# Placing recurrence steps one at a time, and four small moves around them, in an eight-core transformer kernel

## The chip, the cores and the metric

The kernel runs on the eight cores of one Trainium2 chip. Each core takes two of the sixteen sequences and runs the same program; the cores exchange nothing. The metric is the device time of the slowest core, in microseconds (us). A core has a matrix engine (TensorE, PE in the views, with its weight loads PEld), a vector engine (VectorE, DVE), a scalar engine (ScalarE, ACT), a general engine (GpSimd, POOL) and an engine that here only issues DMAs (SP). Each engine runs its instructions in the order in which they are written; they meet at semaphores.

## The reference, cut to what matters

Six blocks act on `x` of shape (16, 256, 128), each behind a layer norm and a residual sum:

```python
x = x + 0.5 * ffn(norm(x))          # two linear maps folded into one
x = x + mixer(norm(x))              # recurrence, then normed attention over 16 heads
x = x + 0.5 * ffn(norm(x))
x = x + 0.5 * moe(norm(x))          # attention, 8 heads, 8 experts per head, top 1
x = x + gla(norm(x))                # gated recurrence, 16 heads of 8
x = x + 0.5 * moe(norm(x))
```

Both recurrences are a scan over 256 steps:

```python
S = decay_t * S + k_t[:, None] * v_t[None, :]     # 8 x 8 states in each of 16 heads
o_t = einsum(q_t, S)
```

A moe block takes the values of every expert, `x @ value_experts[e]`, keeps for each row and head those of the expert with the largest gate, weighs them by a causal softmax, and applies the output matrix of the chosen expert.

## The kernel before, in words

A core holds its two sequences, A and B (n = 0 and 1), as 256 rows in two tiles of 128. The mixer and the first two feed-forward blocks of both come first, until about 78 us. Then four **runs** follow (`moe_tensor`, `moe_scalar`, `moe_vector`): run 0 is the first moe block of A, run 1 that of B, run 2 and 3 the second moe blocks of A and B. The rest of the mixer of B lies in run 0, the gated recurrence (gla) of A in run 1, that of B in run 2; nothing lies in run 3.

A run has a **head** and an **out stage**. In the head, PE makes the scores of 8 heads and 16 blocks of expert values (`expert_values`, L1126 to L1128, three matmuls into one of two PSUM banks), and DVE reduces the scores (`largest`, L1305) and copies the chosen values out of each block (`select`, L1293). `expert_values(j)` waits until select j-2 is done (`s.selected`). From block 8 on, PE turns one head's probabilities (`turn_probs`, L1152) ahead of each block. Then `weigh` (L1165) multiplies probabilities and values; it waits for 15 selects, and before its second step for all 16. The out stage then runs 16 steps on PE (`expert_outputs`, L1179), each on a tile that DVE has masked (L1339); DVE first scales the weighed values (L1331).

The order beside a run is written out by hand. A stage is a generator with a tuple of points; `beside.until(point)` runs every part of it whose point has been reached. Point 0 is the run's start, 1 to 8 follow selects and expert blocks 0 to 7, 9 to 16 follow blocks 8 to 15, 17 follows `weigh`, 18 to 33 follow the 16 output steps. The gla stage has one tuple for each engine (`GLA_AT`).

The gla on DVE (`gla_vector`): low parts of the values (`value_low`, L444), four chunks of one outer product (L463, 128x512, reads PSUM) and two scans (L476, 128x256, all operands in SBUF), then a reduction (L1515), a root and the gating. The **query product** (`query_states`, L485, 128x1024, SBUF) multiplies four scanned states by the queries; there are two halves, both on POOL in the gla. `sum_states` (L495) adds a half up on PE. The sums go by ACT back to PE (turned, L1420), to the reduction on DVE, and by POOL (gating, L1498) to PE once more (turned, L1425; out, L1430).

The mixer of A at the start (`mixer_front_*`, n = 0) has the same recurrence: its first query product is on POOL, its second on DVE. Between its steps PE runs **fillers** (`keep_clock`, L191): matmuls of zeros, whose results nobody reads. Behind the mixers, PE makes the queries and keys of run 0, turns the second sequence's queries and keys (L607), and issues the first scores of B's attention (L802) at point 44, ahead of run 0.

## Time and profile before

| | |
|---|---|
| time, median of 3 runs | 285.51 us (284.92 to 285.63) |
| time of the profiled execution | 285.16 us |
| span of its slowest core (core 3) | 283.4 us |
| spans of the eight cores | 280.8 to 283.4 us |
| busy: PE, DVE, ACT, POOL | 92%, 74%, 45%, 20% of the span |
| chain that ended last: PE, DVE, issue, ACT, POOL | 59%, 24%, 6%, 5%, 3% |
| DVE all_states L476 (scans) | 28.2 us in 32, mean 920 ns |
| POOL L485 (query products) | 14.2 us in 6, mean 2369 ns |
| PE L191 (fillers) | 39.4 us in 284 |

The time exceeds the slowest core's span by 1.76 us, which lies around the program. PE is busy through nearly the whole span, but a busy PE is partly fillers, and a matmul at a lower granted clock is busy for longer. So the table tells little by itself: one must look at which engine ends each stage. A row of the timeline below is: start in us from the span's start, busy us, engine, source line, operation, tiles, number of instructions merged; in brackets the idle time ahead of the first and the engine that ended it.

### The profile page before, as it was taken

To read this page: it belongs to the slowest core of one execution; us is meant where nothing else is said; L and a number is where in the kernel's file an instruction comes from. 1 tells how busy PE (TensorE), PEld (TensorE's weight loads), DVE (VectorE), ACT (ScalarE), POOL (GpSimd) and SP (SyncE) were. 2 spreads that over 40 slices of the span, in tenths; PEclk is the share of its full clock that TensorE was granted. 3 is DMA by queue.
4 is the path that set the end of the run, shared out by engine and by line. 5 is a ranking of instruction groups with operands and counts; after the bars stand their busy time and mean duration, and the time that the engine had idled before them with its cause. 6 is when DMAs were issued, how large, how long until landed. Compare 5 with 4: busy or idle time off the path is not lost.

```text
span 283.4 us, 5184 instructions; the slowest of 8 cores (280.8 to 283.4 us)
## 1 busy us (share of the span) xinstructions
PE 260.3 (92%) x1942; PEld 198.8 (70%) x1942; DVE 210.0 (74%) x522; ACT 126.3 (45%) x360; POOL 56.4 (20%) x55
## 2 busy tenths in 40 slices
PE   8889989999989999999986998999869989999996
PEld 6577775457855567988664687886646879767795
DVE  2659779938776448867789777686996876797773
ACT  2154466831678962032793420427835113387000
POOL 4403034993100002110013313100134121000000
PEclk9799999999999999999999799999997999999999
DMA  6996000000009230000750100007511000084100
GB/s 159 321 340 217 2 0 0 3 0 2 0 11 220 76 75 0 2 0 2 164 139 33 45 0 2 0 8 166 130 26 54 0 2 0 24 197 127 53 0 19
DMA packets 7561, 18.57 MB, mean 66 GB/s; under 512 B 1072, under 2 KB 4592, under 8 KB 7280
## 3 DMA queue, kind: packets, MB, share of 16 engines
q1 hardware_dynamic: 7536, 18.24, 24.4%
q8 instruction: 15, 0.25, 0.4%
q14 instruction: 10, 0.08, 0.1%
HBM read 17.81 MB, written 0.43 MB: 64 GB/s over the span
## 4 chain that ended last, share of the span: by engine, by line
PE 59%; DVE 24%; issue 6%; ACT 5%; POOL 3%; DMA 1%; POOLq 0%; DVEq 0%; ACTq 0%
PE bank L1179 15%; PE bank L1126 5%; PE bank L191 4%; PE bank L1127 4%; PE bank L1128 4%; DVE all_states L476 4%; DVE mixer_vaug L1293 4%; PE bank L818 3%; PE bank L1152 3%; PE bank L802 2%; DVE all_turned_place L1339 2%; PE bank L982 2%; PE bank L1165 2%; DVE all_stats L164 2%; PE bank L495 2%
## 5 line engine op out<-in xcount | busy, mean ns | idle before, releaser
L1293 DVE COPY_PREDICATED mixer_vaug<-moe_onehot,bank 128x512 f32<-128x512 uint32 x64 | 45.1, 728 | 17.1 <-PE bank L1128 16.9
L1179 PE MATMUL bank<-all_pack_moe_o,all_turned_place 128*128 128x128 f32 x352 | 44.7, 278 | 1.4 <-DVE all_turned_place L1339 0.8
L1179 PEld LDWEIGHTS bank<-all_pack_moe_o,all_turned_place 128*128 128x128 f32 x352 | 41.5, 192 | 3.4 <-DVE all_turned_place L1339 1.7
L191 PE MATMUL bank<-all_clock_rows 128*128 128x256 bf16 x284 | 39.4, 287 | 1.1 <-POOL all_clock_rows L239 1.1
L1126 PE MATMUL bank<-all_experts_high,moe_n_high 128*128 128x512 f32 x64 | 30.9, 483 | 7.6 <-DVE mixer_vaug L1293 7.5
L1339 DVE TENSOR_TENSOR all_turned_place<-moe_masks,mixer_probs 128x512 f32<-128x512 bf16 x44 | 31.5, 738 | 8.7 <-PE bank L1179 8.3
L191 PEld LDWEIGHTS bank<-all_clock_rows 128*128 128x128 bf16 x284 | 27.6, 103 | 9.9 <-issue 3.3
L1233 ACT ACTIVATE all_turned_place<-bank,moe_top_gate 128x256 f32<-128x256 f32 x64 | 23.4, 417 | 21.9 <-PE bank L1152 21.7
L1224 ACT ACTIVATE mixer_probs<-mixer_probs,moe_minus_max 128x128 f32<-128x128 f32 x64 | 28.3, 443 | 5.1 <-DVE moe_minus_max L1305 5.0
L476 DVE TENSOR_TENSOR_SCAN all_states<-all_decay,all_states 128x256 f32<-128x256 f32 x32 | 28.2, 920 | 0.5
L1127 PE MATMUL bank<-all_low_moe_v,moe_n_high 128*128 128x512 f32 x64 | 25.9, 405 | 0.0
L1128 PE MATMUL bank<-all_experts_high,moe_n_low 128*128 128x512 f32 x64 | 25.9, 405 | 0.0
L174 POOL TENSOR_TENSOR all_rstd<-all_var_eps,all_minus_half 128x2 f32<-128x2 f32 x12 | 9.5, 791 | 82.5 <-DVE all_var_eps L169 82.4
L1305 DVE CUSTOM_DVE_ANT_0 mixer_probs<-bank,all_pack_moe_masks 128x128 f32<-128x128 f32 x64 | 19.0, 353 | 4.9 <-PE bank L1111 4.5
L1126 PEld LDWEIGHTS bank<-all_experts_high,moe_n_high 128*128 128x128 f32 x64 | 12.5, 195 | 14.4 <-DVE mixer_vaug L1293 11.2
L1179 PE MATMUL bank<-all_pack_moe_o,moe_picked 128*128 128x128 f32 x160 | 21.7, 278 | 0.7 <-DVE moe_picked L1339 0.7
L485 POOL TENSOR_TENSOR all_prod<-all_states,all_qT 128x1024 f32<-128x1024 f32 x6 | 14.2, 2369 | 36.6 <-DVE all_states L476 36.6
L1179 PEld LDWEIGHTS bank<-all_pack_moe_o,moe_picked 128*128 128x128 f32 x160 | 19.5, 192 | 1.2 <-DVE moe_picked L1339 1.2
L1152 PE MATMUL bank<-all_pack_ffn,mixer_probs 128*128 128x128 f32 x96 | 17.0, 288 | 0.0
L1152 PEld LDWEIGHTS bank<-all_pack_ffn,mixer_probs 128*128 128x128 f32 x96 | 12.1, 147 | 5.5 <-issue 2.4
L1339 DVE TENSOR_TENSOR moe_picked<-moe_masks,mixer_probs 128x512 f32<-128x512 bf16 x20 | 13.8, 688 | 2.6 <-PE bank L1179 2.3
L1128 PEld LDWEIGHTS bank<-all_experts_high,moe_n_low 128*128 128x128 f32 x64 | 12.5, 195 | 2.9
(212 smaller groups left out, 433.9 us busy)
## 6 DMA issues: line engine op xcount, KB each, us to landing
moe_masks<-masks_out SPq DMA_DIRECT2D x32, 256.0 KB, 6.1
all_pack_moe_v<-in_moe_v SPq DMA_DIRECT2D x1, 2048.0 KB, 16.1
all_pack_moe_o<-in_moe_o SPq DMA_DIRECT2D x1, 2048.0 KB, 22.2
moe_coefs<-coefs_out SPq DMA_DIRECT2D x16, 128.0 KB, 3.2
all_pack_mix_back<-in_mix_back SPq DMA_DIRECT2D x1, 640.0 KB, 8.9
all_pack_moe_front<-in_moe_front SPq DMA_DIRECT2D x1, 608.0 KB, 10.4
all_pack_mix_front<-in_mix_front SPq DMA_DIRECT2D x1, 581.5 KB, 7.8
all_pack_gla<-in_gla SPq DMA_DIRECT2D x1, 520.5 KB, 22.6
```

Of the source, the lines that this page charges most:

```text
L191: pe.matmul(k.bank[bank][:, T:2 * T], k.clock_rows[:, 0:P], k.clock_rows[:], start=fresh, stop=True, skip_group_check=True)
L476: dve.tensor_tensor_scan(s.M[:, e, :], s.decay[:, n, :], s.kv[:, e, :], 0.0, ALU.mult, ALU.add).then_inc(s.scan_done, 1)
L1126: pe.matmul(out, high, k.experts_high[:, e, :], start=True, stop=False)
L1127: pe.matmul(out, high, k.experts_low[:, e, :], start=False, stop=False)
L1128: pe.matmul(out, low, k.experts_high[:, e, :], start=False, stop=True).then_inc(s.experts_ready, 1)
L1152: ins = pe.transpose(s_banks[h % 2][:, b * P:(b + 1) * P], s.probs[:, h, b * P:(b + 1) * P], w["ident"])
L1179: ins = pe.matmul(acc[:, t * C:(t + 1) * C], s.picked[g % 3][:, j, t * P:(t + 1) * P], w["moe_o"][:, p, e + j, :], start=(g == 0 and j == ...
L1224: ins = act.activation(s.probs[:, h, at], s.probs[:, h, at], ACT.Exp, scale=-1.0, bias=s.minus_max[:, h, t:t + 1], accum_out=s.sums[:, t * ...
L1233: ins = act.activation(s.probsT[:, h, at], s_banks[h % 2][:, at], ACT.Copy, scale=s.top_gate[:, t * EH + h:t * EH + h + 1])
L1293: dve.copy_predicated(s.values[:, t, :, :], s.onehot[:, t, :, e:e + 1].bitcast(U32).broadcast_to([P, EH, EK]), e_banks[j % 2][:, :].rearra ...
L1305: ins = dve.tensor_tensor_reduce(s.probs[:, h, at], s_banks[h % 3][:, at], k.w["mask_rows"][:, at], -1.0, -MASKED, ALU.add, ALU.min, s.min ...
L1339: dve.tensor_tensor(s.picked[g % 3], s.masks[:, p, e:e + 2, :], s.oT[:, p, :].unsqueeze(1).broadcast_to([P, 2, T]), ALU.mult).then_inc(s.p ...
```

## The change

1. `GLA_AT`, `gla_vector`: in runs 1 and 2 each outer product and each scan has a point of its own (before: one outer product and two scans together at 7, 9, 10 and 12). `value_low` moves from 4.5, behind the scores, to 6, behind selects 4 and 5.
2. The second query product of the gla moves from POOL to DVE, to point 16, behind the last select.
3. On PE `sum_states` of the second half moves from 16, ahead of `weigh`, to 17, behind it; the turning of the sums from 17 to 18, behind the first output step. Two spreads of values move by one or two points, the gate projection by one.
4. Mixer of A: the first query product moves from POOL to DVE, behind the second chunk of the scan.
5. Fillers of the mixer of A: 22 to 12 ahead of the first transposes, 30 to 28 ahead of the second sum, 5 to 4 ahead of the query and key rows, 40 to 46 ahead of the turning.
6. The first two steps of B's attention on PE move from point 44 to 99.5, that is to the start of run 0, and block 0 of run 0's expert values moves ahead of them (before: behind the first scores of run 0).

```diff
-GLA_AT = {"tensor": (2.5, 4, 4.5, 6.5, 8, 9, 10, 11, 13, 16, 17, 22, 23), "scalar": (2, 3, 4, 4, 4, 5, 17, 17, 20, 20, 27),
-          "pool": (0, 4, 12, 12, 17, 17, 21), "vector": (0, 0.5, 4.5, 7, 9, 10, 12, 20, 22, 25)}
+GLA_AT = {"tensor": (2.5, 4, 4.5, 6.5, 8, 10, 12, 12, 13, 17, 18, 22, 23), "scalar": (2, 3, 4, 4, 4, 5, 17, 17, 20, 20, 27),
+          "pool": (0, 4, 12, 17, 17, 21), "vector": (0, 0.5, 6, 7, 7, 8, 9, 10, 10, 11, 12, 13, 13, 14, 15, 16, 20, 22, 25)}
...
-B_ATTENTION_AT = {"tensor": (44, 44, 101, 101, 103, 103, 105, 105, 107, 107, 109, 109, 110, 110, 111, 111, 112, 112, 113, 113),
+B_ATTENTION_AT = {"tensor": (99.5, 99.5, 101, 101, 103, 103, 105, 105, 107, 107, 109, 109, 110, 110, 111, 111, 112, 112, 113, 113),
...
-def outer_and_scan(dve, s, v_bank, v_bias, n, chunk):
+def outer(dve, s, v_bank, v_bias, n, chunk):
...
+def scan(dve, s, n, e):
+
+    if e == 0:
         dve.wait_ge(s.decay_ready, n + 1)
-
-    if n and chunk % 2 == 0:
-        dve.wait_ge(s.prod_ready[chunk // 2], n)
-    for e in (2 * chunk, 2 * chunk + 1):
-        dve.wait_ge(s.kv_done, of(n, e + 1, D))
-        dve.tensor_tensor_scan(s.M[:, e, :], s.decay[:, n, :], s.kv[:, e, :], 0.0, ALU.mult, ALU.add).then_inc(s.scan_done, 1)
+    if n and e % (D // 2) == 0:
+        dve.wait_ge(s.prod_ready[e // (D // 2)], n)
+    dve.wait_ge(s.kv_done, of(n, e + 1, D))
+    dve.tensor_tensor_scan(s.M[:, e, :], s.decay[:, n, :], s.kv[:, e, :], 0.0, ALU.mult, ALU.add).then_inc(s.scan_done, 1)
+
+def outer_and_scan(dve, s, v_bank, v_bias, n, chunk):
+
+    outer(dve, s, v_bank, v_bias, n, chunk)
+    scan(dve, s, n, 2 * chunk)
+    scan(dve, s, n, 2 * chunk + 1)
...
-    keep_clock(pe, k, (1, 7)[n], (22, 12)[n], fresh=True)
+    keep_clock(pe, k, (1, 7)[n], (12, 12)[n], fresh=True)
...
-            keep_clock(pe, k, PROJ_BANKS[0], 30)
+            keep_clock(pe, k, PROJ_BANKS[0], 28)
...
-        keep_clock(pe, k, 7, 5, fresh=True)
+        keep_clock(pe, k, 7, 4, fresh=True)
...
-        keep_clock(pe, k, 1, 40)
+        keep_clock(pe, k, 1, 46)
...
     ln_power(pool, k, s, 1, 1)
-    query_states(pool, s, 0, 0)
     pool.wait_ge(s.parts_ready, 1)
...
         outer_and_scan(dve, s, k.bank[V_BANKS[n][chunk]], k.w["mix_bv"], n, chunk)
+        if n == 0 and chunk == 1:
+            query_states(dve, s, n, 0)
...
+    if r == 0:
+        pe.wait_ge(s.k_ready, 2)
+        expert_values(0)
     beside.until(AT_START)
...
         if p == 0:
-            if r == 0:
-                expert_values(0)
             turn_masks()
...
     query_states(pool, s, n, 0)
     yield at[3]
-    query_states(pool, s, n, 1)
-    yield at[4]
...
     for chunk in range(D // 2):
-        yield at[3 + chunk]
-        outer_and_scan(dve, s, k.bank[GLA_V_BANKS[chunk]], None, n, chunk)
-    yield at[7]
+        yield at[3 + 3 * chunk]
+        outer(dve, s, k.bank[GLA_V_BANKS[chunk]], None, n, chunk)
+        for e in (2 * chunk, 2 * chunk + 1):
+            yield at[4 + chunk + e]
+            scan(dve, s, n, e)
+    yield at[15]
+    query_states(dve, s, n, 1)
+    yield at[16]
```

## Rows read from the trace of the kernel before

**Rows 1.** The view of all cores: span and mean granted clock of TensorE.

```profile
core 3: 283.4 us, clock 0.982
core 5: 280.8 us, clock 0.994
```

**Rows 2.** Timeline of DVE on core 3, run 1, from the low parts to the gating.

```profile
142.36 0.69 DVE L444 TENSOR_TENSOR all_v_parts<-bank,all_v_parts 64x512 fp32r<-64x512 f32 x1 [1.12 <-ACT all_v_parts L437]
...
145.44 0.73 DVE L1293 COPY_PREDICATED mixer_vaug<-moe_onehot,bank 128x512 f32<-128x512 uint32 x1
...
146.86 1.27 DVE L476 TENSOR_TENSOR_SCAN all_states<-all_decay,all_states 128x256 f32<-128x256 f32 x2
...
152.12 0.68 DVE L463 TENSOR_TENSOR all_states<-bank,all_kT 128x512 f32<-128x512 f32 x1
152.83 2.35 DVE L476 TENSOR_TENSOR_SCAN all_states<-all_decay,all_states 128x256 f32<-128x256 f32 x2
...
158.21 0.71 DVE L1293 COPY_PREDICATED mixer_vaug<-moe_onehot,bank 128x512 f32<-128x512 uint32 x1
...
162.24 0.74 DVE L1293 COPY_PREDICATED mixer_vaug<-moe_onehot,bank 128x512 f32<-128x512 uint32 x1 [0.29 <-PE bank L1128]
164.34 0.69 DVE L1331 TENSOR_TENSOR mixer_probs<-bank,moe_coefs 128x512 f32<-128x512 f32 x1 [1.36 <-PE bank L1165]
...
167.60 0.58 DVE L1515 TENSOR_REDUCE gla_ms<-mixer_qk_sq 128x32 f32<-128x256 f32 x1
```

**Rows 3.** Timeline of POOL on core 3, run 1: the first query product.

```profile
151.69 2.37 POOL L485 TENSOR_TENSOR all_prod<-all_states,all_qT 128x1024 f32<-128x1024 f32 x1 [7.79 <-DVE all_states L476]
```

**Rows 4.** Timeline of PE on core 3, run 1, from block 12 on.

```profile
155.86 0.50 PE L1126 MATMUL bank<-all_experts_high,moe_n_high 128*128 128x512 f32 x1 [2.29 <-DVE mixer_vaug L1293]
...
162.13 0.64 PE L495 MATMUL bank<-all_prod,all_pack_mix_back 128*32 128x256 f32 x8
...
162.70 2.82 PE L1165 MATMUL bank<-all_turned_place,mixer_vaug 128*64 128x256 f32 x32
...
165.90 2.02 PE L1179 MATMUL bank<-all_pack_moe_o,all_turned_place 128*128 128x128 f32 x16
...
171.84 0.44 PE L1425 MATMUL bank<-all_pack_ffn,mixer_oT 128*128 128x128 f32 x2 [0.74 <-POOL mixer_oT L1498]
```

**Rows 5.** Windows: stretch, us, busy us of PE, PEld, DVE, ACT, POOL, granted clock (PEclk), DMA; core 3.

```profile
159.00:161.00 2.00, 2.00 (x7) 1.52 (x6) 0.74 (x1) 0.73 (x2) 1.74 (x1) 0.51 0.00 0
```

**Rows 6.** Timeline of DVE on core 5, run 1.

```profile
142.21 0.69 DVE L444 TENSOR_TENSOR all_v_parts<-bank,all_v_parts 64x512 fp32r<-64x512 f32 x1 [1.12 <-ACT all_v_parts L437]
...
162.97 0.69 DVE L1331 TENSOR_TENSOR mixer_probs<-bank,moe_coefs 128x512 f32<-128x512 f32 x1 [1.36 <-PE bank L1165]
```

**Rows 7.** Timeline at the start of the mixer of A: core 3 (three rows), then core 0.

```profile
11.41 3.92 PE L191 MATMUL bank<-all_clock_rows 128*128 128x256 bf16 x22
...
13.10 0.86 DVE L183 TENSOR_SCALAR all_norm<-all_x,all_mean_var,all_rstd 128x128 f32<-128x128 f32 x2 [0.48 <-POOL all_rstd L174]
...
15.17 0.38 PE L198 MATMUL bank<-all_pack_ffn,all_norm 128*128 128x128 f32 x2
...
13.26 0.44 PE L198 MATMUL bank<-all_pack_ffn,all_norm 128*128 128x128 f32 x2 [0.35 <-DVE all_norm L183]
```

**Rows 8.** Timeline of core 3, the later steps of the mixer of A.

```profile
25.09 2.88 DVE L476 TENSOR_TENSOR_SCAN all_states<-all_decay,all_states 128x256 f32<-128x256 f32 x2
...
29.94 1.23 DVE L485 TENSOR_TENSOR all_prod<-all_states,all_qT 128x1024 f32<-128x1024 f32 x1
...
39.69 2.13 PE L607 MATMUL bank<-all_pack_ffn,mixer_parts 128*128 128x128 f32 x16 [1.01 <-DVE mixer_parts L762]
```

**Rows 9.** Timeline of PE on core 3, the start of run 0.

```profile
78.81 0.50 PE L802 MATMUL bank<-mixer_second_turned 32*128 32x256 f32 x4 [0.83 <-ACT mixer_second_turned L688]
...
80.10 0.50 PE L1126 MATMUL bank<-all_experts_high,moe_n_high 128*128 128x512 f32 x1
...
80.89 0.38 PE L1136 MATMUL bank<-all_pack_ffn,moe_onehot 128*64 128x128 f32 x2
```

More of the change, by code:

```diff
@@ L468, in outer_and_scan @@
                                      s.kT[:, n, :], ALU.add, ALU.mult).then_inc(s.kv_done, 1)
-    if chunk == 0:
+def scan(dve, s, n, e):
+    if e == 0:
         dve.wait_ge(s.decay_ready, n + 1)
-    if n and chunk % 2 == 0:
-        dve.wait_ge(s.prod_ready[chunk // 2], n)
-    for e in (2 * chunk, 2 * chunk + 1):
-        dve.wait_ge(s.kv_done, of(n, e + 1, D))
-        dve.tensor_tensor_scan(s.M[:, e, :], s.decay[:, n, :], s.kv[:, e, :], 0.0, ALU.mult, ALU.add).then_inc(s.scan_done, 1)
+    if n and e % (D // 2) == 0:
[6 more added lines that the diff above has]
+    scan(dve, s, n, 2 * chunk + 1)
 def query_states(eng, s, n, half):
@@ L1490, in gla_pool @@
                        k.w["gnorm"].unsqueeze(1).broadcast_to([P, TILES, C]), ALU.mult).then_inc(s.gate_ready, 1)
-    yield at[5]
+    yield at[4]
     pool.wait_ge(s.sigmoid_ready, n + 1)
@@ L1494, in gla_pool @@
     pool.tensor_tensor(s.gate[:], s.gate[:], s.gate_exp[:], ALU.mult).then_inc(s.gate_ready, 1)
-    yield at[6]
+    yield at[5]
     pool.wait_ge(s.on_ready, n + 1)
@@ L1517, in gla_vector @@
     dve.tensor_scalar(s.ms[:], s.ms[:], 1.0 / D, RMS_EPS, ALU.mult, ALU.add).then_inc(s.z_ready, 1)
-    yield at[8]
+    yield at[17]
     refine_root(dve, chain, s, s.ms, n)
@@ L1521, in gla_vector @@
                       s.rs[:].rearrange("p (t h) -> p t h", h=H).unsqueeze(2).broadcast_to([P, TILES, D, H]), ALU.mult).then_inc(s.on_ready, 1)
-    yield at[9]
+    yield at[18]
     dve.wait_ge(s.out_ready, n + 1)
```

## The prediction, written before the changed kernel was run

> **What bounds the kernel now.** I read the view of all cores first. Core 3 needs 283.4 us and core 5 only 280.8, with the higher mean clock [rows 1]: what the slowest core loses is in part clock, so every term below needs a value for a core whose clock falls and one for a core whose clock holds. Then I went down the chain that ended last and read the timeline of each stage that the diff touches.
>
> In runs 1 and 2, which repeat each other, DVE ends the second half of the head. From 145.44 to 158.92 it runs without a pause [rows 2], while PE waits for a select, at worst 2.29 us at 155.86 [rows 4]. One pair of scans in that stretch takes 2.35 us where another takes 1.27 [rows 2]; the slow pair begins while POOL runs its query product, 151.69 to 154.06 [rows 3]. After PE's long pause the granted clock on core 3 is 0.51 in 159 to 161, the lower of its two levels (1.2 of 2.4 GHz) [rows 5]. So PE ends the rest of the head: the last select ends at 162.24 + 0.74 = 162.98. DVE then idles 1.36 us for the weighing [rows 2].
>
> Two places elsewhere end a wait. At the start of the mixer on core 3, 22 fillers at a low rate (3.92 us, 0.18 each) hold PE until 15.17, though the norm they cover is done at 13.10 + 0.86 = 13.96 [rows 7]. At the start of run 0 PE waits 0.83 us for ACT with block 0's matmuls still behind the scores [rows 9].
>
> **The head of runs 1 and 2.** Before, DVE runs from 145.44 to 158.92, 13.48 us, for selects 6 to 12, four outer products, eight scans and two small ones. After, the same stretch must also hold selects 13 to 15, because scans now stand between them: a select shows 0.71 and overlaps its neighbour by some 0.1, so 3 x 0.62 = 1.9. The contention of 2.35 - 1.27 = 1.08 goes, but not all of it: behind POOL's new start (scan 3's end) come a select, an outer product, a select and then scan 4. Those three take about 1.9 of POOL's 2.37 us [rows 2, 3], so scan 4 can stall by 0.5; I take 0.6, between 0 and 1.1. That selects and outer products aren't slowed I take from the outer product inside POOL's stretch: 0.68 at 152.12, where another 128x512 instruction takes 0.69 at 164.34 [rows 2]. Sum 13.48 - 1.08 + 1.9 + 0.6 = 14.9; a scan no longer waits for the outer product directly ahead of it in most places, so I take 14.7. `value_low` behind selects 4 and 5: they can fill part of its 1.12 us idle [rows 2], but PE's first spread comes later; the start of the stretch moves by 0 to 0.7, I take 0.3. The last select then ends at 145.44 + 0.3 + 14.7 = 160.4, **2.5 us earlier on core 3**. On core 5 it ended at 162.97 - 1.36 = 161.61, on a clock 0.15 earlier [rows 2, 6]; there the gain is 161.76 - 160.44 = **1.3**. The difference, 1.2, is what a fall of the clock costs.
>
> Does PE keep up? A block's three matmuls take 0.79 (80.10 to 80.89) [rows 9]; with a turn I estimate 1.1, so 9 for eight blocks, and 2 for spreads, gate and first sum (a sum is 0.64 [rows 4]): under 14.7. So DVE ends the head, and PE's pauses shrink from one of 2.29 to several under about 1.
>
> **The second query product on DVE.** It takes 1.23 us there [rows 8] against 2.37 on POOL [rows 3]. It lies behind the last select and ahead of the scaling L1331, exactly where DVE idles 1.36 for the weighing [rows 2]: cost 0, and 1.2 in each run if the weighing came earlier. POOL's queue loses the product ahead of the gate steps, which idled there anyway.
>
> **The sum behind the weighing.** Its 0.64 us [rows 4] leave the place ahead of `weigh`, where the 2.5 above counts them already, and return between `weigh` and the first output step, where PE waits for DVE's first masked tile: last select to first output step was 165.90 - 162.98 = 2.92 [rows 2, 4] and stays about that: weighing less its first step 2.4, sum 0.6. What is late next is the gla's end. The sum was complete 3.1 us ahead of the first output step, now right with it; the turning follows one step later (1.0, half of the 2.02 for two), and I allow 0.8 for it and ACT's square, so DVE's reduction, before 1.7 behind the first output step (167.60 against 165.90), finds its input at about 1.8 [rows 2, 4]. Behind the reduction on DVE are the masked tiles, of which three are ready. PE already waits 0.74 for POOL's gating at 171.84 [rows 4], so the delay lands there: cost 0.1 to 0.4, I take 0.1 on core 3 and core 5 alike. Net for a run: 2.4 where the clock fell before, 1.2 where it held.
>
> **The mixer of A.** Twelve fillers at core 3's rate take 2.1 us and end near 13.6, before the norm: the transposes start at about 14.0 instead of 15.17, **1.15 earlier on core 3**, and ACT and DVE behind them move with it, since ACT and DVE only wait there. On core 0 they started at 13.26 for the norm alone [rows 7]: gain 0 there. Below zero is possible: fewer fillers leave PE idle about 1.4 us ahead of matmuls on which the chain depends, and if the clock falls the chain's short PE steps cost up to 1.0 more (a filler took 0.18 on core 3, and 39.4 / 284 = 0.14 in the mean of all). I take no fall. The Trainium skill, TensorE: Matmul & The Clock Gate, Part 1, has it that the slow clock is the default and only activity releases it; by that the cut could cost the 1.0 on every core. No row here shows 12 fillers, and on core 3 the 22 did not prevent the low rate.
>
> The first query product on DVE adds 1.23 and takes away a slowing of 2.88 - 1.27 = 1.6 [rows 2, 8]: **0.37 earlier**. 28 fillers instead of 30 end 2 x 0.14 = 0.3 earlier, so that the earlier sum isn't held; four instead of five: 0 to 0.14, I take 0. Six more ahead of the turning add 6 x 0.14 = 0.8 inside PE's 1.01 idle [rows 8]: 0, and each us beyond it would cost in full.
>
> **The start of run 0.** Block 0 takes from 80.10 to 80.89 and moves into the 0.83 of waiting [rows 9]: the masks, the next scores and everything behind them on PE come **0.7 earlier** (bounds 0, if ACT's exponentials and not PE end that head, and 0.8). The wait for the keys (`k_ready`) now stands ahead of block 0, and B's first scores are queued behind it; ACT copies the keys before the turned queries for which PE idled anyway, so 0, and up to 0.8 if that order were the other way.
>
> **The sum.** Core 3: 1.15 + 0.37 + 0.7 + 2 x 2.4 = 7.0, span 276.4. Core 5, whose clock held in run 1: 0.37 + 0.7 + 2 x 1.2 = 3.5, or 4.6 if its start was late like core 3's, span 277.3 or 276.2 [rows 1]. That both arrive near one number is no accident: it is the kernel without falls of the clock. The profiled execution would be 285.16 - 7.0 = 278.1; it lies 0.35 below the median of 285.51. I set the median 0.35 higher, and 0.35 more since one of eight cores will still fall now and then (1.2 at a time). **Forecast: 278.8 us.**
>
> **Rivals.** (a) The clock still falls in both runs on the slowest core, because PE is now idle a little everywhere and about 1 us ahead of the weighing: 2 x 1.2 back, 281.0. For: core 3's mean clock of 0.982 [rows 1], and PE still pauses. Against: the fall came behind a pause of 2.29, and a pause that long is gone. (b) The cut fillers let the clock fall at 13 to 17 us on all cores: the start gains nothing on core 3 and loses 1.0 on the others; 278.8 + 1.2 = 280.0. (c) Slower: PE stays at the lower level through the whole second half of both heads. Then its 11 us there take 22, and the weighing to L1331 about 2: 24 us against 18.9 before (145.44 to 164.34) [rows 2], 5 lost a run and 10 in two, less the 2.2 gained in the mixer and run 0: 293. It decides where about 16 us of a head are at the lower level; what fell on core 3 cost 1.2. (d) The changes trade places: DVE's contention moves to the single scans (1.1 a run) and the sum's delay stalls the out stage by 1 us in each: 278.8 + 3.5 = 282.3. (e) The head's gain is real but something fixed, a transfer or the out stage, waits anyway: 284.7 to 286. Against it: PE's pause of 2.29 and DVE's of 1.36 are each put down to the other of the two [rows 2, 4], none to a transfer.
>
> **How the numbers follow.** Forecast 0.52 (277.4 to 279.9), (a) 0.19, (b) 0.12, (d) 0.06, (e) 0.03, (c) 0.03, better than 277.4 0.05. The range reaches from 276.9, no fall on any core and scan 4 unslowed, to 281.6, (a) with a little of (b). A run of this kernel can be told from no change at about 0.3%, 0.9 us. Faster (all but (c) and (e)): 0.94; same (e): 0.03; slower (c): 0.03.
>
> **What would show it.** Right: runs 1 and 2 with PE's waits for DVE under 1.2 us each, clock 1.00 in both heads, last select to L1331 still about 1.3 us with the query product in it, scans near 0.64 except one; transposes of the mixer waiting for the norm; L1126 of block 0 ahead of L802 with no idle. Wrong: a granted clock of 0.5 at 13 to 17 us or ahead of the weighing; DVE idle in the head for PE; L1425 waiting over 1.2 us for POOL; a wait of PE for the added six fillers.

## The result and the profile after

The changed kernel takes **278.79 us** (median of 4 runs, 278.2 to 279.21) where the kernel before takes 285.22 (284.8 to 285.63) beside it. The ratio is 0.9776, with a 95% interval of 0.9759 to 0.9794. The profiled execution took 278.85 us, 277.1 of it the span of its slowest core, so that 1.75 lie around the span, as before. The forecast was 278.8.

The view of all cores comes first, as in [rows 1]:

```profile
core 0: 277.1 us, clock 0.999
...
core 3: 276.0 us, clock 1.000
```

All eight spans lie between 275.8 and 277.1 us, and no mean clock is under 0.999. In [rows 1] the slowest core stood at 0.982.

The stretch of run 1 that VectorE ended, here on core 0, answers to [rows 2]:

```profile
144.46 0.75 DVE L1304 COPY_PREDICATED mixer_vaug<-moe_onehot,bank 128x512 f32<-128x512 uint32 x1
...
149.84 1.27 DVE L478 TENSOR_TENSOR_SCAN all_states<-all_decay,all_states 128x256 f32<-128x256 f32 x2
...
151.62 0.68 DVE L463 TENSOR_TENSOR all_states<-bank,all_kT 128x512 f32<-128x512 f32 x1
152.21 0.73 DVE L1304 COPY_PREDICATED mixer_vaug<-moe_onehot,bank 128x512 f32<-128x512 uint32 x1
152.84 1.28 DVE L478 TENSOR_TENSOR_SCAN all_states<-all_decay,all_states 128x256 f32<-128x256 f32 x1
...
154.64 0.68 DVE L478 TENSOR_TENSOR_SCAN all_states<-all_decay,all_states 128x256 f32<-128x256 f32 x1
...
158.22 0.70 DVE L1304 COPY_PREDICATED mixer_vaug<-moe_onehot,bank 128x512 f32<-128x512 uint32 x1
158.81 1.32 DVE L494 TENSOR_TENSOR all_prod<-all_states,all_qT 128x1024 f32<-128x1024 f32 x1
160.18 0.69 DVE L1342 TENSOR_TENSOR mixer_probs<-bank,moe_coefs 128x512 f32<-128x512 f32 x1
160.91 1.29 DVE L1350 TENSOR_TENSOR all_turned_place<-moe_masks,mixer_probs 128x512 f32<-128x512 bf16 x2
...
163.70 0.59 DVE L1529 TENSOR_REDUCE gla_ms<-mixer_qk_sq 128x32 f32<-128x256 f32 x1 [0.16 <-ACT mixer_qk_sq L1481]
```

From select 6 (144.46) to the end of the last select (158.22 + 0.70 = 158.92) it takes 14.46 us. One scan, number 4, takes 1.28 us where the others take 0.68. The query product runs in 158.81 to 160.13, and the scaling starts 1.26 after the last select; before it was 1.36 without a product in it.

POOL's first query product on the same core, as in [rows 3], and what TensorE waited for between 144 and 160 us (the waits by engine: total, times, longest), beside its steps behind the weighing, as in [rows 4]:

```profile
151.19 2.38 POOL L494 TENSOR_TENSOR all_prod<-all_states,all_qT 128x1024 f32<-128x1024 f32 x1 [8.71 <-DVE all_states L478]
```

```profile
PE bank L504 <- POOL all_prod L494: 1.0, 1, 1.0
PE bank L1175 <- DVE mixer_vaug L1304: 0.8, 2, 0.5
PE bank L1136 <- DVE mixer_vaug L1304: 0.5, 1, 0.5
```

```profile
161.30 0.64 PE L504 MATMUL bank<-all_prod,all_pack_mix_back 128*32 128x256 f32 x8
161.87 1.16 PE L1189 MATMUL bank<-all_pack_moe_o,all_turned_place 128*128 128x128 f32 x8
...
167.94 0.44 PE L1436 MATMUL bank<-all_pack_ffn,mixer_oT 128*128 128x128 f32 x2 [0.74 <-POOL mixer_oT L1507]
```

The pause of 2.29 us in [rows 4] is gone; the longest wait that is left is 1.0, for POOL. The sum stands between the weighing and the first output step, as forecast. The wait for the gating is still 0.74. The windows of core 0 (stretch, us, busy us of TensorE, granted clock, DMA share, GB/s) show the higher level where [rows 5] showed 0.51:

```profile
157.00:159.00 2.00, 1.24 (x9) 1.00 0.03 8
159.00:161.00 2.00, 2.00 (x26) 1.00 0.00 0
```

The start of the mixer on core 3, as in [rows 7], TensorE and then VectorE:

```profile
10.65 1.47 PE L191 MATMUL bank<-all_clock_rows 128*128 128x256 bf16 x12
13.56 0.44 PE L198 MATMUL bank<-all_pack_ffn,all_norm 128*128 128x128 f32 x2 [1.44 <-DVE all_norm L183]
```

```profile
12.64 0.86 DVE L183 TENSOR_SCALAR all_norm<-all_x,all_mean_var,all_rstd 128x128 f32<-128x128 f32 x2 [0.48 <-POOL all_rstd L174]
```

TensorE now waits 1.44 us for the norm and starts the transposes at 13.56, directly behind it (12.64 + 0.86 = 13.50). The start of run 0 on core 0, as in [rows 9], TensorE and then ScalarE:

```profile
76.85 0.47 PE L1136 MATMUL bank<-all_experts_high,moe_n_high 128*128 128x512 f32 x1
...
77.93 0.50 PE L812 MATMUL bank<-mixer_second_turned 32*128 32x256 f32 x4
...
79.76 0.50 PE L812 MATMUL bank<-mixer_second_turned 32*128 32x256 f32 x4
```

```profile
78.44 1.27 ACT L872 ACTIVATE all_states<-bank,all_exp_shift 128x512 f32<-128x512 f32 x2 [1.14 <-PE bank L812]
```

Block 0 (L1136) lies ahead of B's first scores (L812). From the first scores to the second it is now 79.76 - 77.93 = 1.83 us; on core 0 of the kernel before it was 2.39. The second scores start 0.05 after ScalarE's exponentials of the first ones (78.44 + 1.27 = 79.71).

**Where the time went, stage by stage.** The length of a run is read from one update of x to the next (L1344 before, L1355 after). Core 3: run 1 from 55.77 to 53.29, run 2 from 55.78 to 53.36. Core 5, where no clock fell: 54.55 to 53.29 and 54.63 to 53.40. Run 3, which the diff leaves alone, stays at 37.0. From the first matmul of the stage ahead of the mixer (L354) to the mixer's second-half sum, called the front below, core 3 went from 21.12 to 19.69 and core 0 from 20.03 to 19.69. From B's first scores to the first scaling of run 0, core 0 went from 31.60 to 31.04, core 3 from 31.59 to 31.02. Core 3 so gains 2.48 + 2.42 + 1.43 + 0.57 = 6.9 in the stages; its span fell by 7.4.

### The profile page after: what moved, and what is told of

Read it like the earlier page. It is cut to its first block, busy times and chain, and to the rows that moved or that the text cites. A ratio compares the mean times of both kernels' runs of the same rounds, so it can differ in the third digit from the quotient of the medians.

```text
span 277.1 us, 5170 instructions; the slowest of 8 cores (275.8 to 277.1 us)
## 1 busy us (share of the span) xinstructions
PE 256.1 (92%) x1935; PEld 195.5 (71%) x1935; DVE 210.6 (76%) x525; ACT 127.0 (46%) x360; POOL 50.6 (18%) x52
## 4 chain that ended last, share of the span: by engine, by line
PE 60%; DVE 24%; issue 7%; ACT 5%; POOL 3%; POOLq 0%; DVEq 0%; ACTq 0%
PE bank L1189 16%; PE bank L191 5%; DVE mixer_vaug L1304 4%; PE bank L1136 4%; DVE all_states L478 4%; PE bank L828 3%; PE bank L1138 3%; PE bank L1137 3%; PE bank L812 2%; PE bank L1175 2%; PE bank L1162 2%; PE bank L992 2%; DVE all_stats L164 1%; PE bank L1121 1%; PE bank L616 1%
## 5 line engine op out<-in xcount | busy, mean ns | idle before, releaser
L191 PE MATMUL bank<-all_clock_rows 128*128 128x256 bf16 x277 | 38.8, 288 | 1.1 <-POOL all_clock_rows L239 1.1
L191 PEld LDWEIGHTS bank<-all_clock_rows 128*128 128x128 bf16 x277 | 26.8, 103 | 10.0 <-issue 3.3
L1136 PE MATMUL bank<-all_experts_high,moe_n_high 128*128 128x512 f32 x64 | 30.0, 469 | 1.5 <-DVE mixer_vaug L1304 1.1
L478 DVE TENSOR_TENSOR_SCAN all_states<-all_decay,all_states 128x256 f32<-128x256 f32 x32 | 26.2, 843 | 0.2
L1138 PE MATMUL bank<-all_experts_high,moe_n_low 128*128 128x512 f32 x64 | 25.3, 395 | 0.0
L1137 PE MATMUL bank<-all_low_moe_v,moe_n_high 128*128 128x512 f32 x64 | 25.0, 391 | 0.0
L1136 PEld LDWEIGHTS bank<-all_experts_high,moe_n_high 128*128 128x128 f32 x64 | 12.0, 188 | 7.2 <-DVE mixer_vaug L1304 4.6
L1162 PE MATMUL bank<-all_pack_ffn,mixer_probs 128*128 128x128 f32 x96 | 16.1, 276 | 0.0
L1162 PEld LDWEIGHTS bank<-all_pack_ffn,mixer_probs 128*128 128x128 f32 x96 | 11.5, 140 | 5.0 <-issue 1.6
L1175 PE MATMUL bank<-all_turned_place,mixer_vaug 128*64 128x256 f32 (+1 forms) x128 | 11.9, 331 | 1.7 <-DVE mixer_vaug L1304 1.5
```

Source lines behind the costliest of these rows:

```text
L191: pe.matmul(k.bank[bank][:, T:2 * T], k.clock_rows[:, 0:P], k.clock_rows[:], start=fresh, stop=True, skip_group_check=True)
L478: dve.tensor_tensor_scan(s.M[:, e, :], s.decay[:, n, :], s.kv[:, e, :], 0.0, ALU.mult, ALU.add).then_inc(s.scan_done, 1)
L1136: pe.matmul(out, high, k.experts_high[:, e, :], start=True, stop=False)
L1137: pe.matmul(out, high, k.experts_low[:, e, :], start=False, stop=False)
L1138: pe.matmul(out, low, k.experts_high[:, e, :], start=False, stop=True).then_inc(s.experts_ready, 1)
L1162: ins = pe.transpose(s_banks[h % 2][:, b * P:(b + 1) * P], s.probs[:, h, b * P:(b + 1) * P], w["ident"])
```

## The experiments

The theory was that the terms of the prediction add; the rivals say which of them is worth nothing, or worth more. A comparison has an interval of some 0.2% to 0.4% (0.5 to 1 us), so small effects are read from the stages of the traces, which agree to a few hundredths on all cores whose clock holds. In the edits, `GLA_AT tensor` and `"vector"` stand for those entries of the dictionary.

### Runs 1 and 2 as before, the rest as changed

```diff
-GLA_AT tensor (2.5, 4, 4.5, 6.5, 8, 10, 12, 12, 13, 17, 18, 22, 23)
+GLA_AT tensor (2.5, 4, 4.5, 6.5, 8, 9, 10, 11, 13, 16, 17, 22, 23)
-    "vector": (0, 0.5, 6, 7, 7, 8, 9, 10, 10, 11, 12, 13, 13, 14, 15, 16, 20, 22, 25)
+    "vector": (0, 0.5, 4.5, 7, 7, 7, 9, 9, 9, 10, 10, 10, 12, 12, 12, 16, 20, 22, 25)
     query_states(pool, s, n, 0)
+    query_states(pool, s, n, 1)
...
-    query_states(dve, s, n, 1)
```

> Runs 1 and 2 as in the kernel before (outer products and scans together, second query product on POOL, sum ahead of the weighing); the front, the first query product and expert block 0 as changed. Theory, the terms add as in the prediction: a run gets 2.4 us longer on a core whose clock falls in the head and 1.2 on one whose clock holds; the slowest core sets the time, so 278.8 + 4.8 = 283.6, and the run's length from one update of x to the next is back at 55.7 on a core with a granted clock near 0.5 in its head. Rival, the gain of the runs was only idle time moved about, and what counted was the front: within 1 us of 278.8.

Measured: 285.26 us, ratio to the kernel before 1.0 (0.9985 to 1.0015). The rival falls: with runs 1 and 2 as before, nothing of the gain is left in the time. But the theory's 283.6 is 1.7 short, although the front (19.69 us) and run 0 (31.0) keep their gain on all cores. The traces say why. On cores 0 and 5, without a fall, the runs take 54.5 and 54.9 us, so the layout alone gives 1.25 and 1.5 (expected 1.2); in run 2, TensorE stands 0.24 us for POOL's second product, which it does not on core 5 before (54.63 us). On cores 6 and 7 run 1 takes 55.75, 1.2 more. On cores 1 to 4 it takes 56.9, 2.4 more: there the clock was low about twice as long. The windows of core 1:

```profile
154.00:156.00 2.00, 1.61 (x7) 0.50 0.62 173
156.00:158.00 2.00, 2.00 (x13) 0.50 0.07 23
158.00:160.00 2.00, 2.00 (x7) 0.50 0.00 0
160.00:162.00 2.00, 2.00 (x13) 0.84 0.00 0
```

Before, on core 3, one stretch of 2 us (158 to 160) stood wholly at the lower level, with partly low ones ahead of it (0.88) and behind it (0.76); here it is three in a row. So in this layout a fall costs 1.2 or 2.4, and the slowest of eight cores shows the costlier case. Core 1 is then 56.97 + 55.78 - 53.28 - 53.40 = 6.1 longer in the two runs than the changed kernel, close to the 6.5 between the medians.

### Only TensorE's pause filled, in the kernel before

```diff
         turn_probs(h)
+        if r in (1, 2) and h == 4:
+            pe.wait_ge(s.coefsT_ready, r + 1)
+            keep_clock(pe, k, 2, 14, fresh=True)
         expert_values(EH + h)
```

> The kernel before with nothing moved; 14 filler matmuls (some 1.8 us) are put in TensorE's pause of 2.29 us ahead of expert block 12 in runs 1 and 2. Theory, a clock that falls behind that pause costs 1.2 us a run on the cores where it falls and nothing on the others, so the slowest core comes to the others' time: 285.2 - 2.4 = 282.8, and the spread between the cores' spans shrinks from 2.6 to under 1. Rival, the fall of the clock is hidden behind VectorE and the core's loss has other causes: 285.2 within 0.5, or more where the fillers delay block 12.

Measured: 282.73 us, ratio 0.991 (0.9891 to 0.9928), expected 282.8. Nothing is moved and nothing is saved; the fillers only stand in the pause (TensorE, core 4):

```profile
152.25 1.69 PE L191 MATMUL bank<-all_clock_rows 128*128 128x256 bf16 x14
154.71 0.50 PE L1126 MATMUL bank<-all_experts_high,moe_n_high 128*128 128x512 f32 x1 [0.76 <-DVE mixer_vaug L1296]
```

The idle time ahead of block 12 went from 2.29 to 0.76, every core's mean clock is 0.999 or 1.000, and the runs take 54.5 and 54.6 us on all eight. The spread of the spans fell from 2.6 to 1.6 us, not to under 1: the two slowest, cores 4 and 5, wait 2.1 us for a transfer of coefficients in run 3, which takes 38.2 and 37.8 us there and 37.0 to 37.2 elsewhere, and the cores start up to about 1 us apart. This shows the price of the falls by themselves: **2.5 us** of the time. The clock was not a by-product of a slow core, it made it slow.

### Outer product and two scans together again

```diff
-GLA_AT tensor (2.5, 4, 4.5, 6.5, 8, 10, 12, 12, 13, 17, 18, 22, 23)
+GLA_AT tensor (2.5, 4, 4.5, 6.5, 8, 9, 10, 11, 13, 17, 18, 22, 23)
-    "vector": (0, 0.5, 6, 7, 7, 8, 9, 10, 10, 11, 12, 13, 13, 14, 15, 16, 20, 22, 25)
+    "vector": (0, 0.5, 4.5, 7, 7, 7, 9, 9, 9, 10, 10, 10, 12, 12, 12, 16, 20, 22, 25)
```

> The changed kernel, but each outer product of runs 1 and 2 again with its two scans directly behind it, at the old points; the second query product stays on VectorE and the sum behind the weighing. Theory, single placement is what carries the gain, by taking away PE's pause of 2.3 us with the fall of the clock behind it, and the slow pair of scans: only the 0.64 us of the sum per run is kept of the runs' gain, 283.6 - 1.3 = 282.3. Rival, moving the second product and the sum is what carries it: 279 to 280.

Measured: 285.54 us, ratio 1.0018 (1.0004 to 1.0031). The pause and the slow pair of scans are back (VectorE, then TensorE, core 3):

```profile
150.61 2.36 DVE L478 TENSOR_TENSOR_SCAN all_states<-all_decay,all_states 128x256 f32<-128x256 f32 x2
```

```profile
153.64 0.50 PE L1136 MATMUL bank<-all_experts_high,moe_n_high 128*128 128x512 f32 x1 [2.28 <-DVE mixer_vaug L1304]
```

Runs without a fall take 54.9 and 55.0 us (core 3's run 1, core 1's run 2), 0.3 to 0.4 more than the same runs on core 5 before. So the second product on VectorE and the sum behind the weighing gain nothing in the old layout; they cost a little, and the expected 0.64 a run isn't there. The last select ends no earlier (29.66 us into the run on core 3, 29.69 on core 5 before): in the kernel before, the sum of 162.13 to 162.77 ran beside the last select, 162.24 to 162.98 [rows 2, 4], for which the weighing waits anyway. Behind the scaling the runs are 0.5 longer (23.96 and 24.05 us for 23.50): on core 3, POOL's first gate step (159.59) takes 1.53 us beside VectorE's product, and the two masked tiles that then meet its second one (161.50) take 1.63. Without single placement, then, nothing of the runs' gain is left; with it, they gain 54.9 - 53.3 = 1.6 where the clock holds, and the falls. What single placement gives without the other two edits no run shows.

### Second query product on POOL again

```diff
     query_states(pool, s, n, 0)
     yield at[3]
+    query_states(pool, s, n, 1)
...
-    query_states(dve, s, n, 1)
```

> The changed kernel, but the second query product of runs 1 and 2 on POOL again, ahead of the gate steps, the sum still behind the weighing. Theory, it is off the path either way, as it lay in VectorE's idle 1.3 us ahead of the scaling: on POOL it takes 2.4 us from the last scan's end, 158.3 to 160.7, ends before the sum needs it, and the gate steps behind it end 3 us before they are needed: 278.8 within 0.4. Rival, POOL's product slows VectorE's last select and the scaling, or its gate steps come late for the output: 0.5 to 1 per run, 279.8 to 280.8.

Measured: 279.58 us, ratio 0.9806 (0.9788 to 0.9824), 0.8 more than the changed kernel; the runs take 53.85 and 53.65, 0.57 and 0.25 more. That lies between the two expectations. The head is not longer (last select to scaling 1.26 here too); all of it lies behind the scaling, where POOL's gate steps now run while VectorE makes masked tiles (POOL, then VectorE, core 3):

```profile
158.13 2.37 POOL L494 TENSOR_TENSOR all_prod<-all_states,all_qT 128x1024 f32<-128x1024 f32 x1 [4.82 <-DVE all_states L478]
160.46 0.65 POOL L1499 TENSOR_TENSOR mixer_qk<-mixer_qk,all_pack_gla 128x256 f32<-128x256 f32 x1
161.25 0.99 POOL L1504 TENSOR_TENSOR mixer_qk<-mixer_qk 128x256 f32<-128x256 f32 x1
```

```profile
160.66 2.12 DVE L1350 TENSOR_TENSOR all_turned_place<-moe_masks,mixer_probs 128x512 f32<-128x512 bf16 x2
```

Two masked tiles take 2.12 us where 1.29 is usual (160.91 on core 0 after). So the place on VectorE does not merely cost 0, it is worth 0.8 in the two runs.

### Sum ahead of the weighing

```diff
-GLA_AT tensor (2.5, 4, 4.5, 6.5, 8, 10, 12, 12, 13, 17, 18, 22, 23)
+GLA_AT tensor (2.5, 4, 4.5, 6.5, 8, 10, 12, 12, 13, 16, 17, 22, 23)
```

> The changed kernel with the second-half sum of runs 1 and 2 again ahead of the weighing, the product that it needs still on VectorE behind the last select. Theory, the weighing is then queued on TensorE behind the product's 1.3 us and the sum's 0.64, so the scaling comes 1.9 later; the 0.6 that the sum takes behind the weighing comes back at most in part: 1.3 to 1.9 per run, 281.4 to 282.6 with the clock at its higher level, more where the new pause lets it fall. Rival, the outputs wait for another engine anyway and the place of the sum is worth under 0.3 per run: 278.8 to 279.4.

Measured: 285.11 us, ratio 1.0011 (1.0002 to 1.002). On cores 2, 4 and 7, without a fall, the runs take 55.2 and 55.3 us, 1.9 more each, the upper end of the expectation; the time is above the expected 281.4 to 282.6 by falls of the clock on the other cores. TensorE stands 2.62 us for the product, and VectorE 2.26 for the weighing (core 2):

```profile
158.84 0.64 PE L504 MATMUL bank<-all_prod,all_pack_mix_back 128*32 128x256 f32 x8 [2.62 <-DVE all_prod L494]
```

```profile
161.05 0.69 DVE L1342 TENSOR_TENSOR mixer_probs<-bank,moe_coefs 128x512 f32<-128x512 f32 x1 [2.26 <-PE bank L1175]
```

On the other five cores the clock falls behind that new pause in one run or both, as the window of core 1 shows, and where it does a run takes 56.4 to 56.9, 1.1 to 1.6 more than without:

```profile
160.00:162.00 2.00, 2.00 (x16) 0.50 0.00 0
```

Once the product is on VectorE, the sum has to stand behind the weighing; the two edits are one.

### Three small terms undone

22 fillers:

```diff
-    keep_clock(pe, k, (1, 7)[n], (12, 12)[n], fresh=True)
+    keep_clock(pe, k, (1, 7)[n], (22, 12)[n], fresh=True)
```

> The changed kernel with 22 fillers again at the start of the mixer of A instead of 12. Theory, they only hold TensorE where they run at the lower clock level (3.9 to 4.2 us for 22): there the transposes come 1.15 us later, elsewhere not at all, since 22 at the higher level take 2.6 us and end before the norm. The slowest core sets the time, and not every execution has such a core: 278.8 to 279.9, nearer the first. Rival, fewer fillers have a price in clock that more would take away: 278 or less, with every granted clock at 1.00.

Measured: 278.70 us, ratio 0.9787 (0.9769 to 0.9805). On all eight cores the 22 fillers took 2.56 us and ended before the norm (TensorE, core 0):

```profile
11.41 2.56 PE L191 MATMUL bank<-all_clock_rows 128*128 128x256 bf16 x22
14.32 0.44 PE L198 MATMUL bank<-all_pack_ffn,all_norm 128*128 128x128 f32 x2 [0.35 <-DVE all_norm L183]
```

No core of this profile was at the lower level there, so the term of 1.15 does not show, and in these executions the cut is worth nothing measurable. That the low rate can also meet 12 fillers shows core 1 of the kernel with the grouped scans:

```profile
11.34 2.77 PE L191 MATMUL bank<-all_clock_rows 128*128 128x256 bf16 x12
13.93 0.48 PE L198 MATMUL bank<-all_pack_ffn,all_norm 128*128 128x128 f32 x2
```

There 12 take 2.77 us (2.1 was estimated) and still end about with the norm, which is done at 13.88. The front takes 19.73 us on this core, against 19.69 where the clock holds.

First query product of the mixer on POOL again:

```diff
+    query_states(pool, s, 0, 0)
...
-        if n == 0 and chunk == 1:
-            query_states(dve, s, n, 0)
```

> The changed kernel with the first query product of the mixer of A on POOL again. Theory, POOL's product slows the pair of scans beside it by 1.6 us, more than the product's own 1.23 on VectorE: the second-half sum of the mixer comes 0.35 later, 279.15. Rival, the wait only moves, since fillers and the turning behind it are set by another engine: 278.8 within 0.2.

Measured: 279.22 us, ratio 0.9803 (0.9785 to 0.9821). From L354 to the second-half sum it takes 20.04 us on core 0, 0.35 more than after. POOL, then VectorE:

```profile
23.58 2.36 POOL L494 TENSOR_TENSOR all_prod<-all_states,all_qT 128x1024 f32<-128x1024 f32 x1 [6.98 <-DVE all_states L478]
```

```profile
24.19 2.89 DVE L478 TENSOR_TENSOR_SCAN all_states<-all_decay,all_states 128x256 f32<-128x256 f32 x2
```

The pair of scans takes 2.89 again, where it takes 1.26 after.

Block 0 of run 0 behind the first scores again:

```diff
-B_ATTENTION_AT tensor (99.5, 99.5, 101, ...)
+B_ATTENTION_AT tensor (44, 44, 101, ...)
...
-    if r == 0:
-        pe.wait_ge(s.k_ready, 2)
-        expert_values(0)
...
         if p == 0:
+            if r == 0:
+                expert_values(0)
             turn_masks()
```

> The changed kernel with block 0 of run 0 behind the first scores again. Theory, block 0 then lies between the scores and everything else on TensorE in that head: first scores to the first scaling is back at 31.6 us from 31.0, the time at 279.4. Rival, ScalarE's exponentials end that head: 278.8 within 0.2, the 0.57 us seen between the two traces having come from elsewhere.

Measured: 279.24 us, ratio 0.9802 (0.9786 to 0.9818). First scores to the first scaling are back at 31.6 us, first to second scores at 2.40 (TensorE, core 0):

```profile
76.54 0.50 PE L812 MATMUL bank<-mixer_second_turned 32*128 32x256 f32 x4 [0.83 <-ACT mixer_second_turned L697]
...
78.94 0.50 PE L812 MATMUL bank<-mixer_second_turned 32*128 32x256 f32 x4
```

Here the exponentials end at 77.05 + 1.27 = 78.32, 0.6 before the second scores at 78.94, so TensorE's own queue sets them; in the changed kernel ScalarE does.

### Towards a better version

Outer product 3 ahead of scan 4, to see what slows it:

```diff
         yield at[3 + 3 * chunk]
-        outer(dve, s, k.bank[GLA_V_BANKS[chunk]], None, n, chunk)
+        if chunk < 3:
+            outer(dve, s, k.bank[GLA_V_BANKS[chunk]], None, n, chunk)
         for e in (2 * chunk, 2 * chunk + 1):
             yield at[4 + chunk + e]
+            if e == 4:
+                outer(dve, s, k.bank[GLA_V_BANKS[3]], None, n, 3)
             scan(dve, s, n, e)
```

```diff
-GLA_AT tensor (2.5, 4, 4.5, 6.5, 8, 10, 12, 12, 13, 17, 18, 22, 23)
+GLA_AT tensor (2.5, 4, 4.5, 6.5, 8, 10, 11, 12, 13, 17, 18, 22, 23)
```

> The changed kernel with outer product 3 of runs 1 and 2 ahead of scan 4 instead of behind scan 5, and its spread one step earlier on TensorE, so that POOL's product is nearly over when scan 4 begins. Theory, scans stall while POOL's product runs and outer products do not: scan 4 takes 0.7 instead of 1.28, each run gets 0.5 to 0.6 shorter, 277.7. Rival, spread 3 comes late or delays an expert block, and VectorE waits where it was slowed before: 278.8 or more.

Measured: 278.27 us, ratio 0.9769 (0.9752 to 0.9786); runs of 53.08 and 53.16, only 0.2 shorter. VectorE, core 0:

```profile
153.34 0.69 DVE L478 TENSOR_TENSOR_SCAN all_states<-all_decay,all_states 128x256 f32<-128x256 f32 x1
...
155.46 0.75 DVE L1304 COPY_PREDICATED mixer_vaug<-moe_onehot,bank 128x512 f32<-128x512 uint32 x1 [0.24 <-PE bank L1138]
```

Scan 4 takes 0.69, as forecast: the stall was POOL's doing. But a select now waits 0.24 for TensorE, which had stood 0.95 for POOL's product with an expert block queued behind it:

```profile
153.61 0.64 PE L504 MATMUL bank<-all_prod,all_pack_mix_back 128*32 128x256 f32 x8 [0.95 <-POOL all_prod L494]
```

So the first-half sum goes one step later too:

```diff
-GLA_AT tensor (2.5, 4, 4.5, 6.5, 8, 10, 11, 12, 13, 17, 18, 22, 23)
+GLA_AT tensor (2.5, 4, 4.5, 6.5, 8, 10, 11, 12, 14, 17, 18, 22, 23)
```

> As outer3_early, and the first-half sum of runs 1 and 2 one step later on TensorE, behind another expert block. In outer3_early TensorE stood 0.95 us at that sum for POOL's product, and VectorE then 0.24 for a select's expert block. Theory, that wait is what took half of the gain of the unslowed scan: without it a run gets another 0.2 to 0.3 shorter, 52.8 us from update to update, 277.8. Rival, the second query product and the weighing end the head whatever the sum does: 278.2.

Measured: 277.53 us, ratio 0.9743 (0.9729 to 0.9757); runs of 52.70 and 52.81, another 0.38 and 0.35. The sum no longer waits, and the scaling now stands for TensorE's weighing, not for the product (VectorE, core 0):

```profile
157.67 1.21 DVE L494 TENSOR_TENSOR all_prod<-all_states,all_qT 128x1024 f32<-128x1024 f32 x1
159.03 0.69 DVE L1342 TENSOR_TENSOR mixer_probs<-bank,moe_coefs 128x512 f32<-128x512 f32 x1 [0.16 <-PE bank L1175]
```

The last gate product on VectorE, in the changed kernel:

```diff
-    yield at[5]
-    pool.wait_ge(s.on_ready, n + 1)
-    pool.wait_ge(s.gate_ready, of(n, 2, 2))
-    pool.tensor_tensor(flat(s.gated_o[:]), flat(s.on[:]), s.gate[:], ALU.mult).then_inc(s.gated_ready, 1)
...
+    dve.wait_ge(s.on_ready, n + 1)
+    dve.wait_ge(s.gate_ready, of(n, 2, 2))
+    dve.tensor_tensor(flat(s.gated_o[:]), flat(s.on[:]), s.gate[:], ALU.mult).then_inc(s.gated_ready, 1)
```

> The changed kernel with the last gate product of runs 1 and 2 on VectorE, directly behind the normalised output, instead of on POOL. In the changed kernel TensorE stands 0.7 us for POOL's 1.10 us there, and VectorE 0.72 for TensorE behind it. Theory, that handover is on the path: on VectorE it takes 0.4, and a run gets 0.5 to 0.7 shorter, 277.4 to 277.8. Rival, the expert outputs set the end of a run, and VectorE's masked tiles come 0.4 later for it: 278.8 to 279.6.

Measured: 278.19 us, ratio 0.9766 (0.9753 to 0.978); runs of 53.0 and 53.1, 0.28 shorter, half of what was expected. TensorE's wait of 0.74 is gone, and a shorter one for a masked tile, which now stands behind the gate product on VectorE, takes its place:

```profile
166.51 1.16 PE L1189 MATMUL bank<-all_pack_moe_o,moe_picked 128*128 128x128 f32 x8 [0.16 <-DVE moe_picked L1350]
```

Both together, the points and `gla_vector` of outer3_sum_late with the two hunks of gate_on_vector:

> The edits of outer3_sum_late and gate_on_vector together. They lie in different stretches of a run, the head and its outputs. Theory, they add: 0.58 + 0.28 per run, 53.28 - 0.86 = 52.4 us from update to update, 277.0 to 277.2. Rival, the earlier head lets the outputs wait for masked tiles on VectorE, so only the larger of the two is kept: 277.5.

Measured: **277.01 us**, ratio 0.9719 (0.9698 to 0.974); runs of 52.44 and 52.52. They add: 53.28 - 0.58 - 0.28 = 52.42. This version is faster than both kernels; its median lies 1.8 us below the changed one's.

## Why the prediction was right, and where it missed

**The head.** DVE ends it, as forecast: 14.46 us against 14.7, with scan 4 stalled by 0.6, the value taken. The start of the stretch moved by 0.43 (144.46 - 130.66 on core 0 after, 145.44 - 132.07 on core 3 before, each from the update of x), 0.3 was taken. The last select ends 30.91 - 28.26 = 2.65 earlier in the run than on core 3 before, forecast 2.5, and 29.69 - 28.26 = 1.43 earlier than on core 5, whose clock held, forecast 1.3. That selects and outer products aren't slowed beside POOL held: inside POOL's product the select at 152.21 took 0.73 and the outer product 0.68.

**The contention.** A scan waits for POOL's whole product: it ends at 151.19 + 2.38 = 153.57, and scan 4, begun at 152.84, ends 0.55 later at 154.12, no more than a scan's own time; with the mixer's first product on POOL, a pair ends 1.14 behind the product (27.08 against 25.94), where a pair takes 1.26. With outer product 3 moved ahead of it, scan 4 began when POOL's product was nearly over (153.34, the product ending at 153.47), and took 0.69. The Trainium skill, SBUF — State Buffer, section "SBUF: two separate sides", has it so: VectorE and GpSimd share a pair of ports under an exclusive lock, and an operation of VectorE with two SBUF inputs blocks for the whole instruction of a GpSimd operation that reads SBUF and started first. The trace agrees: scans and masked tiles, whose two inputs are in SBUF, were stalled (1.28 for 0.68, 2.12 for 1.29), selects and outer products, with one input in a PSUM bank, were not.

**The second query product.** Its cost of 0 held: the scaling comes 1.26 behind the last select with the product on VectorE or on POOL. What the prediction passed over is the other side, that POOL's gate steps "idled there anyway": with the product ahead of them they collide with the masked tiles, so the move is worth 0.8 us in two runs.

**The sum.** First output step 2.95 behind the last select (2.92 before), the reduction 1.83 behind that (1.8 forecast). But the reduction comes 3.52 behind the scaling instead of 3.26, and a run is 0.26 longer from the scaling to its end (23.76 against 23.50): the term taken as 0.1 measures 0.26, inside its bounds. Net per run 2.65 + 0.10 - 0.26 = 2.49; forecast 2.4.

**The clock.** Its step, that the fall follows the pause and goes with it, is shown from both sides: filling the pause in the kernel before takes the falls away, a new pause of 2.62 brings them back. Not each such pause brings one: core 5 before, and cores 2, 4 and 7 of the kernel with the sum ahead of the weighing, had it without. The profile of the changed kernel shows no fall in a head, and of the 32 mean clocks in its four executions one is under 0.999 (0.994, on a core of 276.4 us). So rivals (a), (b) and (c) fell; (d) and (e) with the lengths of the runs. What missed is the size: "what a fall of the clock costs" is 1.2 or 2.4 in the old layout, by how long it lasts. Two cores of the profile before had the longer kind in run 2 (57.1 and 57.2 us on cores 0 and 6) beside the shorter in run 1; the step was sized on cores 3 and 5 alone.

**The mixer.** 1.43 on core 3 against 1.15 + 0.37 = 1.52, and 0.34 on core 0 against 0.37. The query's part is shown (0.35). The fillers' part is real on cores 3 and 5, the two on which the 22 took 3.92 and 4.23 us instead of 2.56: their front took 21.12 and 21.13 us before, that of the other six 20.03. With 12 fillers the lower level was met too, on four cores of the kernels run here (2.61 to 2.77 us for the 12), and their front took 19.73 to 19.94 instead of 19.69. So on a core at the lower level 22 fillers cost 1.1, near the 1.15 forecast, and 12 at most 0.25. In the time it counts for less: cores 0 and 6 stood at 282.7 and 283.0 us without it, so it was worth at most 0.4 of the slowest core's time, and where no core met the lower level 22 fillers measure the same as 12. The sum was made for cores 3 and 5, which were both held up in the front, though others stood close behind. The Trainium skill, TensorE: Matmul & The Clock Gate, Part 1, speaks of a slow default that activity releases, by which the cut could have cost 1.0; with 12 fillers the eight cores of the changed kernel's profile ran them in 1.47 us each time, 0.12 a filler, so that price did not come there.

**Run 0.** The term of 0.7 measures 0.57. Its lower bound named the reason, ScalarE's exponentials: they now end at 79.71, and the second scores wait for them.

**The total.** That 278.79 meets the forecast of 278.8 to the hundredth is luck. The profiled execution was forecast at 278.1, a span of 276.4, and took 278.85 and 277.1. The 0.7 that was added to it stood for a median above the profiled time (it lies 0.06 below) and for one core that still falls (none did in this profile); instead the slowest core is now core 0, the one that starts last (L354 at 10.63 us, 9.42 on core 4), which no term held. Two rivals don't add up either: (a), 278.8 + 2.4, is 281.2 and not 281.0, and (d) has 4.2 over two runs, of which the forecast holds 1.4 already (0.6 and 0.1 a run), so 281.6 and not 282.3; neither came about. What the change gained has two parts. Every execution lists span and clock of each core: the cores of the kernel before with a clock of 0.997 or more averaged 280.3 us (15 cores in 20 executions), those of the changed kernel 276.4 (31 in 4). So the layout gave 3.9, and the falls on the slowest core the other 2.5, which is what filling the pause measured. Of the 3.9 the stages of such cores explain 2.5 + 0.57 + 0.34 = 3.4; the other 0.5 stays open, since the cores' starts differ by more. Open is too which core gets a fall, and which the long one: with the old runs 1 and 2 beside the new front, four cores had the long one in run 1, among them the slowest; in the profile before two had it, in run 2, and neither was the slowest. That fits the time, in which the 0.9 that the front and run 0 gained does not show.

## What to carry over

Look for the long pause of TensorE in each stage and price the clock behind it apart from the pause itself; filling that one pause with matmuls that compute nothing shows how much of a gain is clock. Make the sum for every core that stands near the slowest, not for the slowest alone, since the next one takes its place. Place VectorE's operations with two SBUF inputs away from POOL's long products, and put in their place those that read a PSUM bank.

## What was not expected of the hardware

The fall of the clock comes in two sizes on the same code: with the old runs 1 and 2, a run of 54.5 us takes 55.75 on some cores and 56.97 on others of one execution. POOL is held up as VectorE is: its second gate step took 0.73 us alone (163.82 on core 3 before) and takes 1.53 after (159.19 on core 0), where VectorE's query product runs until 160.13. It costs nothing here, since the gate is needed only at 166.8.
